# The second cross-attention's outputs on 32-column strips with one addition, and the next context's float16 copy on ScalarE instead of VectorE

## The chip, the cores and the metric

The kernel runs on one core of a Trainium2 chip. The metric is the device time in microseconds (us); lower is better. The engines are named as in the profile: PE is TensorE's matrix unit and PEld its weight loads, DVE is VectorE, ACT is ScalarE, POOL is GpSimd, SP is SyncE, which here only issues DMAs.

## The reference

Two layers of a perceiver-like block on 32 batches of 32 tokens (width 512): in each layer a cross-attention to a context of 257 rows (width 384), a second attention, and a mixture of experts. The change is in layer 1's cross-attention, which has 16 heads of 32:

```python
q = _split_heads(x @ Wq + bq)          # x: [32 batches, 32 tokens, 512]
k = _split_heads(y @ Wk + bk)          # y: the context, [32, 257, 384]
v = _split_heads(y @ Wv + bv)
scores = jnp.einsum('bhqd,bhkd->bhqk', q, k) * scale
weights = jax.nn.softmax(scores, axis=-1)
out = jnp.einsum('bhqk,bhkd->bhqd', weights, v)   # what the strips compute
out = out.transpose(0, 2, 1, 3).reshape(x.shape[0], x.shape[1], D_ATT)
return out @ Wo + bo
```

## The kernel before

The program is six stages with a barrier of all engines between them: `latents`, `cross0`, `middle`, `cross1`, `poly`, `experts`. The change is in `cross1` alone, which walks over the 32 batches. Every product is made of float16 pairs: a number is kept as a high and a low half, and a product is three matmuls (high by high, high by low, low by high), issued by the helper `product` (L106, L107, L108).

Each engine has its own queue, written out in order, and semaphores join them. `walk` calls `body(b, ...)` for each batch. The batches overlap by one: the body of batch b makes the keys and values of b and finishes the attention of b-1. Its order on each engine is:

- PE: `scores(b-1)` (L1971: 48 matmuls on 32x32 tiles of the array, result `dpS`), `keys(b)` (36 matmuls into `dpK`), `values(b)` first half (9 matmuls into `dpO`), `turn_probs(b-1)` (9 transposes of the probabilities `dpr`, L1980 and L1982), `values(b)` second half (9 into `dpV`), `outputs(b-1)` (24 matmuls into `dpO`, then 4 of L1995 for the last key and its tail).
- DVE: `softmax_max(b-1)` (L1803, then `dnm` L1805), `high(b+1)` (L1786, the float16 copy of the next context `ctxin` into `LT`), `softmax_scale(b-1)` twice (L1810, L1813), `key_low(b)` (L1792), `value_low` first half (L1798), `probs_low(b-1)` (L1821 twice, L1823), in every second batch `next_low` (L1829, a weight of the next stage), `value_low` second half, `out_sum(b-1)` (L1836).
- ACT: `exps(b-1)` (L1895), `key_high(b)` (L1884), `value_high` first half (L1889), `probs_high(b-1)` (L1901, L1903), `value_high` second half, in every second batch `next_high` (L1907), `out_high(b-1)` (L1912).
- POOL: `gather_key(b)`, `low(b+1)` (L1756, the low half of the next context, which waits for `high`), `out_low(b-1)` (L1767).
- SP: the loads of the context two batches ahead, of the small tail `v3`, and of the next stage's weights.

`outputs` computes, for each group k of four heads, the values of all four heads against the probabilities of all four: a result of 128 rows by 4 x 32 columns in `pO`, of which only the four diagonal 32x32 blocks are wanted. `out_sum` picks these blocks with four additions of 32x128 and adds the bias. In the trace the tile LT[0] has the name `KL` and LT[1] the name `dLT`; `dvb` are the values, `dPT` the turned probabilities, `dPTt` the turned tail, `dzo` the sum.

Of the kernel before, what the change touches and what calls it, by code (L numbers as in the profile page):

```python
# [24 lines left out]
ALU = mybir.AluOpType  # L25
ACT = mybir.ActivationFunctionType
# [3 lines left out]
P = 128  # L30
# [1651 lines left out]
def cross1(st):  # L1682
# [8 lines left out]
    with ExitStack() as c:  # L1691
# [17 lines left out]
        pVs = (pO[:, :, :].rearrange("p g n -> p (g n)"), pV[:, :])  # L1709
        block = c.enter_context(nc.Block())  # L1710
        hl = lambda t, *ix: (t[(slice(None), 0, *ix)], t[(slice(None), 1, *ix)])
        by_head = lambda k: pO[:, k, :].rearrange("p (j q) -> p j q", j=BPT)
        W5, cols5 = st["W5"], st["W5cols"]
        at5 = [sum(cols5[:n]) for n in range(len(cols5))]
        raw5 = [*st["W5in"][0:12], *st["W5in"][0:2], st["W5in"][12]]
# [32 lines left out]
        @block.gpsimd  # L1748
        def _(pool):
            sig.begin(pool, "d_olo", "d_xlo")  # L1750
            for u in range(2):
                pool.memset(v3[u][:, :], 0.0).then_inc(sig["d_const"], 1)

            def low(b, u):
                pool.wait_ge(sig["d_xhi"], b + 1)
                pool.tensor_tensor(LT[u][:, 1, :, :], xT[u][:, :, :], LT[u][:, 0, :, :], ALU.subtract).then_inc(sig["d_xlo"], 1)  # L1756

            def gather_key(b, u):
                if not isinstance(b, int) or b >= 2:
                    pool.wait_ge(sig["d_s"], b - 1)  # L1760
                pool.tensor_copy(khat[u][:, :, :, FULL:SC], K1R[:, :, :, ds(b, 1)]).then_inc(sig["d_kr"], 1)

            def out_low(b):
                pool.wait_ge(sig["d_ohi"], b + 1)
                sig.passed(pool, "pool")
                dst = XT[:, :, :, ds(b * S, S)]
                pool.tensor_tensor(dst[:, 1, :, :], zo[:, :, :], dst[:, 0, :, :], ALU.subtract).then_inc(sig["d_olo"], 1)  # L1767

            def body(b, u, prev, nxt):
                gather_key(b, u)  # L1770
                if nxt:
                    low(b + 1, 1 - u)
                if prev:
                    out_low(b - 1)

            walk(pool, body, None, lambda: out_low(B - 1))

        @block.vector
        def _(dve):
            sig.begin(dve, "d_klo", "d_vlo", "d_z", "d_xhi")  # L1780

            def high(b, u):
                dve.wait_ge(kept[f"d_x{u}"], 8 * b + (16 - 8 * u))
                if not isinstance(b, int) or b >= 2:
                    dve.wait_ge(sig["d_v"], 2 * b - 2)
                dve.tensor_copy(LT[u][:, 0, :, :], xT[u][:, :, :]).then_inc(sig["d_xhi"], 1)  # L1786

            def key_low(b, u, half):
                for m in (2 * half, 2 * half + 1):
# [41 lines left out]
            def out_sum(b):  # L1831
                dve.wait_ge(sig["d_o"], b + 1)
                dve.wait_ge(sig["d_olo"], b + STARTS["d_olo"])
                for j in range(BPT):
                    r = slice(j * S, (j + 1) * S)
                    dve.tensor_tensor(zo[r, :, :], pO[r, :, r],  # L1836
                                      vecs[r, VAT["bv1"]:VAT["bv1"] + CK].unsqueeze(2).broadcast_to([S, CK, S]), ALU.add)\
                       .then_inc(sig["d_z"], 1)

            def body(b, u, prev, nxt):  # L1840
                if prev:
                    softmax_max(b - 1)
                if nxt:
                    high(b + 1, 1 - u)
                if prev:
                    softmax_scale(b - 1, 0)
                    softmax_scale(b - 1, 1)
                key_low(b, u, 0)
                key_low(b, u, 1)
                value_low(2 * b, u, 0)  # L1850
                if prev:
                    probs_low(b - 1, 0)
                    probs_low(b - 1, 1)
                if b % 2 and b >= 3:
                    next_low((b - 3) // 2)
                value_low(2 * b + 1, u, 1)
                if prev:
                    out_sum(b - 1)
# [16 lines left out]

        @block.scalar
        def _(act):
            sig.begin(act, "d_exp")

            def key_high(b, u):  # L1880
                for m in range(CK):
                    if m % 2 == 0:
                        act.wait_ge(sig["d_k"], 2 * b + m // 2 + 1)
                    act.activation(khat[u][:, 0, m, 0:FULL], pK[m // 2][:, (m % 2) * FULL:(m % 2 + 1) * FULL], ACT.Identity,  # L1884
                                   bias=vecs16[:, VAT["bk1"] + m:VAT["bk1"] + m + 1]).then_inc(sig["d_khi"], 1)

            def value_high(q, u, i):
                act.wait_ge(sig["d_v"], q + 1)
                act.activation(vb[u][:, i, 0, :], pVs[i], ACT.Copy, scale=1.0 / WS).then_inc(sig["d_vhi"], 1)  # L1889

            def exps(b):
                act.wait_ge(sig["d_nm"], b + 1)
                act.wait_ge(sig["d_pt"], 2 * b + STARTS["d_pt"])
                for g in range(G):
                    act.activation(pr[:, g, :], pS[:, g, 0:SC], ACT.Exp, bias=nm[:, g:g + 1], scale=SCALE,  # L1895
                                   accum_out=rsum[:, g:g + 1]).then_inc(sig["d_exp"], 1)

            def probs_high(b, half):
                act.wait_ge(sig["d_pt"], 2 * b + half + 1 + STARTS["d_pt"])
                gs = slice(2 * half, 2 * half + 2)  # L1900
                act.activation(PT[:, 0, gs, :], pS[:, gs, 0:2 * P], ACT.Copy).then_inc(sig["d_pthi"], 1)  # L1901
                if half:
                    act.activation(PTt[:, :], pS[0:3 * G, G - 1, 2 * P:3 * P], ACT.Copy).then_inc(sig["d_pthi"], 1)  # L1903

            def next_high(n):
                act.wait_ge(kept[f"w5_in{n}"], 16)
                act.activation(W5[:, 0, at5[n]:at5[n] + cols5[n]], raw5[n], ACT.Copy, scale=WS).then_inc(sig["d_w5hi"], 1)  # L1907

            def out_high(b):
                act.wait_ge(sig["d_z"], BPT * b + BPT + STARTS["d_z"])  # L1910
                sig.passed(act, "act")
                act.activation(XT[:, 0, :, ds(b * S, S)], zo[:, :, :], ACT.Copy).then_inc(sig["d_ohi"], 1)  # L1912

            def body(b, u, prev, nxt):
                if prev:
                    exps(b - 1)
                key_high(b, u)
                value_high(2 * b, u, 0)
                if prev:
                    probs_high(b - 1, 0)  # L1920
                    probs_high(b - 1, 1)
                value_high(2 * b + 1, u, 1)
                if b % 2 == 0 and b >= 2:
                    next_high((b - 2) // 2)
                if prev:
                    out_high(b - 1)

            def after():
                exps(B - 1)
                probs_high(B - 1, 0)  # L1930
                probs_high(B - 1, 1)
                out_high(B - 1)

            walk(act, body, None, after)

        @block.tensor
        def _(pe):
# [13 lines left out]
            def values(b, u, i):  # L1951
                if i == 0:
                    if not isinstance(b, int) or b:
                        pe.wait_ge(sig["d_vlo"], 2 * b - 1 + STARTS["d_vlo"])
                        pe.wait_ge(sig["d_z"], BPT * b - BPT + STARTS["d_z"])
                else:
                    pe.wait_ge(sig["d_vlo"], 2 * b + STARTS["d_vlo"])
                for k in range(XK):
# [26 lines left out]
            def outputs(b, u, nxt=1):  # L1985
                pe.wait_ge(sig["d_vlo"], 2 * b + 2 + nxt + STARTS["d_vlo"])
                pe.wait_ge(sig[f"d_v3_{u}"], 32 * b + (64 - 32 * u))
                pe.wait_ge(sig["d_ptlo"], 3 * b + 3)
                for k in range(CK):
                    fs = slice(k * P, (k + 1) * P)  # L1990
                    for i in range(2):
                        cs = slice(i * P + k * S, i * P + (k + 1) * S)
                        product(pe, by_head(k), (vb[u][:, i, 0, fs], vb[u][:, i, 1, fs]), hl(PT, slice(0, G), cs), k == 0 and i == 0, False, True)
                for k in range(CK):
                    m = pe.matmul(by_head(k), v3[u][:, k * P:(k + 1) * P], PTt[:, k * S:(k + 1) * S].unsqueeze(1).broadcast_to([3 * G, BPT, S]),  # L1995
                                  start=False, stop=k == CK - 1, skip_group_check=True)
                m.then_inc(sig["d_o"], 1)

            def body(b, u, prev, nxt):
# [10 lines left out]
            def after():  # L2010
                scores(B - 1, (B - 1) % 2)
                turn_probs(B - 1)
                pe.wait_ge(sig["d_z"], BPT * (B - 1) + STARTS["d_z"])
                outputs(B - 1, (B - 1) % 2, 0)

            walk(pe, body, None, after)
# [914 lines left out]
```

## Time and profile before

| | |
|---|---|
| median of 3 runs | 1756.78 us (1755.2 to 1763.71) |
| the profiled execution, its own time | 1754.3 us |
| span from its first to its last instruction | 1752.5 us |
| mean granted TensorE clock | 0.948 of full speed |
| cross1's own span in the trace | from about 719 us to 1108 us |
| PE busy in it | 369.25 of 389 us |
| DVE, ACT, POOL busy in it | 320.53, 206.88, 70.88 us |

A row of a group gives line, engine, operation, what is written and read, the shape and the count, then the busy time and the mean duration in ns, and the idle time ahead of it with what ended it. In a timeline the first two numbers are start and duration in us; rows with a count are merged, and their duration runs from the first start to the last end. A shape such as 128*32 in front of a matmul's operands is the part of the array that it uses, rows by columns.

### The profile page before, as it was taken

The page shows a single profiled execution, that of the slowest core. Times are in us where ns is not written, and L with a number is a line of the kernel's source. Part 1 is how long each engine was busy: PE and PEld are TensorE (multiplying, and loading weights), DVE is VectorE, ACT ScalarE, POOL GpSimd, SP SyncE. Part 2 cuts the span into 40 slices and gives each one's busy share as a digit, 9 for nine tenths or more (in the row PEclk, how much of TensorE's full clock was granted, in tenths as well). Part 3 has the DMA queues.
Part 4 walks back from the last instruction along what each step waited for, and adds up shares of the span by engine and source line. Part 5 has one row for each costly group of instructions (what it writes and reads, how often), then busy time and mean ns, then how long its engine had stood idle before and what let it go on. Part 6 is the DMA issues. An engine that isn't in the chain of part 4 may idle for free. (4 is left out here: it accounts for less than half of the span.)

```text
span 1752.5 us, 44762 instructions
## 1 busy us (share of the span) xinstructions
PE 1522.9 (87%) x17727; PEld 1063.3 (61%) x17727; DVE 1238.2 (71%) x2855; ACT 905.8 (52%) x1954; POOL 678.2 (39%) x792
## 2 busy tenths in 40 slices
PE   6967999999947997799999999699992699989997
PEld 3534666666635775567766776345551578778876
DVE  7858989998846887588888888377775754454441
ACT  5546777777633443355555555133333465555552
POOL 4547777777610210212211211245552323323332
PEclk9979999999979998899999999799995799999999
DMA  6121111111140000022211110300001775565512
GB/s 231 42 64 32 34 47 47 47 47 47 35 175 1 2 2 1 31 86 86 70 57 38 39 31 18 152 1 14 14 14 66 244 218 146 149 183 158 135 33 71
DMA packets 51301, 127.43 MB, mean 73 GB/s; under 512 B 8144, under 2 KB 20784, under 8 KB 51041
## 3 DMA queue, kind: packets, MB, share of 16 engines
q1 hardware_dynamic: 46066, 112.64, 19.7%
q0 software_dynamic: 5008, 11.64, 3.4%
q8 instruction: 157, 2.57, 0.6%
q14 instruction: 70, 0.57, 0.1%
HBM read 110.83 MB, written 15.68 MB: 72 GB/s over the span
## 5 line engine op out<-in xcount | busy, mean ns | idle before, releaser
L106 PE MATMUL e_pGU<-XT,WB 128*128 128x128 f16 x1344 | 232.3, 222 | 14.2 <-issue 9.0
L108 PE MATMUL e_pGU<-XT,WB 128*128 128x128 f16 x1344 | 232.2, 222 | 4.3 <-issue 4.2
L107 PE MATMUL e_pGU<-XT,WB 128*128 128x128 f16 x1344 | 232.2, 222 | 0.0
L2613 DVE SCALAR_TENSOR_TENSOR WB<-raw,WB 128x1024 f16<-128x1024 f32 x96 | 116.2, 1231 | 79.7 <-ACT WB L2764 79.7
L106 PEld LDWEIGHTS e_pGU<-XT,WB 128*128 128x128 f16 x1344 | 133.6, 99 | 21.2 <-issue 18.8
L108 PEld LDWEIGHTS e_pGU<-XT,WB 128*128 128x128 f16 x1344 | 133.7, 99 | 3.2 <-issue 3.2
L107 PEld LDWEIGHTS e_pGU<-XT,WB 128*128 128x128 f16 x1344 | 133.6, 99 | 1.5
L1767 POOL TENSOR_TENSOR XT<-dzo,XT 128x128 f16<-128x128 f32 x32 | 13.7, 428 | 282.8 <-ACT XT L1912 282.8
L2594 POOL TENSOR_TENSOR XT<-e_mf,XT 128x256 f16<-128x256 f32 x84 | 59.1, 704 | 165.4 <-ACT XT L2778 165.4
L715 POOL TENSOR_TENSOR crn<-css,mhalf 128x8 f32<-128x8 f32 x64 | 112.0, 1750 | 5.3
L2764 ACT ACTIVATE WB<-raw 128x1024 f16<-128x1024 f32 x96 | 97.9, 1044 | 14.7 <-PE e_pY L108 13.7
L2731 DVE SCALAR_TENSOR_TENSOR e_mf<-e_pGU,e_sg 128x256 f32<-128x256 f32 x84 | 35.4, 421 | 84.1 <-ACT e_sg L2776 80.4
L1895 ACT ACTIVATE dpr<-dpS,dnm 128x257 f32<-128x257 f32 x128 | 59.1, 474 | 35.3 <-DVE dnm L1805 35.3
L106 PE MATMUL cpP<-cPT,raw 128*128 128x128 f16 x384 | 69.1, 222 | 8.1 <-DVE raw L810 2.3
L106 PE MATMUL cpK<-W,cLT 128*128 128x512 f16 x192 | 74.3, 387 | 1.0 <-POOL cLT L704 1.0
L107 PE MATMUL cpK<-W,cLT 128*128 128x512 f16 x192 | 73.8, 384 | 0.0
L108 PE MATMUL cpK<-W,cLT 128*128 128x512 f16 x192 | 73.8, 384 | 0.0
L923 ACT ACTIVATE probs<-cpS,cnm 128x289 f32<-128x289 f32 x64 | 31.6, 499 | 78.3 <-DVE cnm L782 78.3
L2778 ACT ACTIVATE XT<-e_mf 128x256 f16<-128x256 f32 x84 | 35.0, 417 | 70.8 <-DVE e_mf L2731 70.8
L108 PE MATMUL cpP<-cPT,raw 128*128 128x128 f16 x384 | 68.4, 220 | 0.0
L107 PE MATMUL cpP<-cPT,raw 128*128 128x128 f16 x384 | 68.4, 220 | 0.0
L2776 ACT ACTIVATE e_sg<-e_pGU 128x256 f32<-128x256 f32 x84 | 31.8, 378 | 63.1 <-PE e_pGU L108 62.4
(571 smaller groups left out, 5500.9 us busy)
## 6 DMA issues: line engine op xcount, KB each, us to landing
raw<-in_WE SPq DMA_DIRECT2D x96, 512.0 KB, 5.8
raw<-in_W SPq DMA_DIRECT2D x37, 512.0 KB, 4.6
ctxin<-in_ctx SPq DMA_DIRECT2D x32, 384.0 KB, 3.5
ctxin<-in_ctxT SPq DMA_DIRECT2D x32, 384.0 KB
cv<-vlat SPq DMA_DIRECT2D x32, 96.0 KB
X<-in_x SPq DMA_DIRECT2D x8, 256.0 KB, 8.5
vlat<-vl SPq DMA_DIRECT2D x8, 256.0 KB, 2.0
dv<-vrem SPq DMA_DIRECT2D x128, 0.8 KB
```

The source lines that it names most:

```text
L106: pe.matmul(out, lh, rh, start=first, stop=False, skip_group_check=shared)
L107: pe.matmul(out, lh, rl, start=False, stop=False, skip_group_check=shared)
L108: return pe.matmul(out, ll, rh, start=False, stop=last, skip_group_check=shared)
L715: pool.tensor_tensor(rn[i][:, :], ss[i][:, :], mhalf[:, 0:H0], ALU.pow).then_inc(sig[f"c0_rn{i}"], 1)
L923: act.activation(pr[:, g, :], pS[:, g, 0:KEYS], ACT.Exp, bias=nm[:, g:g + 1], scale=1.0, accum_out=rsum[:, g:g + 1]).then_inc(sig["c0_exp" ...
L1895: act.activation(pr[:, g, :], pS[:, g, 0:SC], ACT.Exp, bias=nm[:, g:g + 1], scale=SCALE, accum_out=rsum[:, g:g + 1]).then_inc(sig["d_exp"], 1)
L2594: pool.tensor_tensor(mT[:, 1, 2 * g:2 * g + 2, :], mf[g % 2][:, :].rearrange("p (a n) -> p a n", a=2), mT[:, 0, 2 * g:2 * g + 2, :], ALU.s ...
L2613: dve.scalar_tensor_tensor(WB[w][:, 1, a], ring[n][:, :], WS, WB[w][:, 0, a], ALU.mult, ALU.subtract)\
L2731: dve.scalar_tensor_tensor(mf[g % 2][:, :], pGU[g % 2][:, 2 * T:4 * T], 1.0 / WS, sg[g % 2][:, :], ALU.mult, ALU.mult)\
L2764: act.activation(WB[w][:, 0, a], ring[n][:, :], ACT.Copy, scale=WS).then_inc(sig["e_whi"], 1)
L2776: act.activation(sg[g % 2][:, :], pGU[g % 2][:, 0:2 * T], ACT.Silu, scale=1.0 / WS).then_inc(sig["e_sg"], 1)
L2778: act.activation(mT[:, 0, 2 * g:2 * g + 2, :], mf[g % 2][:, :].rearrange("p (a n) -> p a n", a=2), ACT.Copy)\
```

## The change

`outputs` no longer makes the unwanted blocks. Each head's 32 columns of values are loaded alone as weights into one of the four 32-column strips of the array (strip j is head j of the group), and only that head's 32 columns of probabilities are sent through. This gives 96 matmuls of 32 columns by 32 where there were 24 of 128 by 128, and 16 where there were 4 for the tail. The results of all 16 heads lie side by side in 128 columns, so `out_sum` is one addition of 128x128. The 96 matmuls wait only for the second `d_ptlo` of the batch, the 16 for the third.

`high(b+1)` moves from DVE, where it stood behind `softmax_max`, to ACT, where it stands ahead of the exponentials. `low(b+1)` on POOL now waits as well until the scaled probabilities of b-1 are complete (`d_pr`).

```diff
             def low(b, u):
                 pool.wait_ge(sig["d_xhi"], b + 1)
+                if b >= 2:
+                    pool.wait_ge(sig["d_pr"], (G + 1) * (b - 1))
...
             def out_sum(b):
                 dve.wait_ge(sig["d_o"], b + 1)
                 dve.wait_ge(sig["d_olo"], b + STARTS["d_olo"])
-                for j in range(BPT):
-                    r = slice(j * S, (j + 1) * S)
-                    dve.tensor_tensor(zo[r, :, :], pO[r, :, r],
-                                      vecs[r, VAT["bv1"]:VAT["bv1"] + CK].unsqueeze(2).broadcast_to([S, CK, S]), ALU.add)\
-                       .then_inc(sig["d_z"], 1)
+                dve.tensor_tensor(zo[:, :, :], pOut, vecs[:, VAT["bv1"]:VAT["bv1"] + CK].unsqueeze(2).broadcast_to([P, CK, S]), ALU.add)\
+                   .then_inc(sig["d_z"], 1)
...
+            def high(b, u):
+                act.wait_ge(kept[f"d_x{u}"], 8 * b + (16 - 8 * u))
+                if b >= 2:
+                    act.wait_ge(sig["d_v"], 2 * b - 2)
+                act.activation(LT[u][:, 0, :, :], xT[u][:, :, :], ACT.Copy).then_inc(sig["d_xhi"], 1)
...
             def outputs(b, u, nxt=1):
                 pe.wait_ge(sig["d_vlo"], 2 * b + 2 + nxt + STARTS["d_vlo"])
                 pe.wait_ge(sig[f"d_v3_{u}"], 32 * b + (64 - 32 * u))
+                pe.wait_ge(sig["d_ptlo"], 3 * b + 2)
+                for i in range(2):
+                    for n, (a, w) in enumerate(((0, 0), (0, 1), (1, 0))):
+                        for k in range(CK):
+                            for j in range(BPT):
+                                h = slice((k * BPT + j) * HD1, (k * BPT + j + 1) * HD1)
+                                pe.matmul(pOut[j * HD1:(j + 1) * HD1, k, :], vb[u][:, i, a, h], PT[:, w, j, i * P + k * S:i * P + (k + 1) * S],
+                                          start=i == 0 and n == 0 and k == 0, stop=False, skip_group_check=True)
                 pe.wait_ge(sig["d_ptlo"], 3 * b + 3)
                 for k in range(CK):
-                    fs = slice(k * P, (k + 1) * P)
-                    for i in range(2):
-                        cs = slice(i * P + k * S, i * P + (k + 1) * S)
-                        product(pe, by_head(k), (vb[u][:, i, 0, fs], vb[u][:, i, 1, fs]), hl(PT, slice(0, G), cs), k == 0 and i == 0, False, True)
-                for k in range(CK):
-                    m = pe.matmul(by_head(k), v3[u][:, k * P:(k + 1) * P], PTt[:, k * S:(k + 1) * S].unsqueeze(1).broadcast_to([3 * G, BPT, S]),
-                                  start=False, stop=k == CK - 1, skip_group_check=True)
+                    for j in range(BPT):
+                        h = slice((k * BPT + j) * HD1, (k * BPT + j + 1) * HD1)
+                        m = pe.matmul(pOut[j * HD1:(j + 1) * HD1, k, :], v3[u][:, h], PTt[:, k * S:(k + 1) * S],
+                                      start=False, stop=True, skip_group_check=True)
                 m.then_inc(sig["d_o"], 1)
```

On PE, the end of one batch's body before (the last three matmuls of `values`, the first three of the 24, the last of them, the tail, and the next body's `scores`):

```order
5135 L106 MATMUL dpV<-W,KL 128x512
5136 L107 MATMUL dpV<-W,KL 128x512
5137 L108 MATMUL dpV<-W,KL 128x512
5138 L106 MATMUL dpO<-dPT,dvb 128x128
5139 L107 MATMUL dpO<-dPT,dvb 128x128
5140 L108 MATMUL dpO<-dPT,dvb 128x128
...
5161 L108 MATMUL dpO<-dPT,dvb 128x128
5162 L1995 MATMUL dpO<-dPTt,dv_1 128x128 x4
5163 L1971 MATMUL dpS<-dk,XT 32x257 x48
5164 L106 MATMUL dpK<-dLT,W 128x256
```

and the same place in the changed kernel:

```order
4928 L106 MATMUL dpV<-W,KL 128x512
4929 L107 MATMUL dpV<-W,KL 128x512
4930 L108 MATMUL dpV<-W,KL 128x512
4931 L1992 MATMUL dpO<-dPT,dvb 32x32 x96
4932 L1998 MATMUL dpO<-dPTt,dv_1 32x32 x16
4933 L1969 MATMUL dpS<-dk,XT 32x257 x48
4934 L106 MATMUL dpK<-dLT,W 128x256
```

The 28 matmuls between `values` and `scores` have become 112 small ones; nothing else has moved on PE.

On DVE, before, from the additions of one batch to the first scaling of the next batch's probabilities:

```order
1204 L1836 TENSOR_TENSOR dzo<-dpO,vecs 32x128 x4
1205 L1803 TENSOR_REDUCE dmx<-dpS 128x4
1206 L1805 TENSOR_SCALAR dnm<-dmx 128x4
1207 L1786 CAST dLT<-ctxin 128x768
1208 L1810 RECIPROCAL drinv<-drsum 128x2
1209 L1813 TENSOR_SCALAR dpr<-dpr,drinv 128x256 x2
```

and in the changed kernel:

```order
1198 L1830 TENSOR_TENSOR dzo<-dpO,vecs 128x128
1199 L1799 TENSOR_REDUCE dmx<-dpS 128x4
1200 L1801 TENSOR_SCALAR dnm<-dmx 128x4
1201 L1806 RECIPROCAL drinv<-drsum 128x2
1202 L1809 TENSOR_SCALAR dpr<-dpr,drinv 128x256 x2
```

Three additions and the copy are gone from this stretch. The copy now stands on ACT between the output's copy and the exponentials, where there was nothing (changed kernel):

```order
738 L1902 ACTIVATE XT<-dzo 128x4x32
739 L1908 ACTIVATE KL<-ctxin 128x768
740 L1885 ACTIVATE dpr,drsum<-dpS,dnm 128x257 x4
741 L1874 ACTIVATE dk<-dpK,vecs 128x256 x4
742 L1879 ACTIVATE dvb<-dpO 128x512
```

## Rows read from the trace of the kernel before

**Rows 1.** The profile's page, busy time of each engine:

```profile
PE 1522.9 (87%) x17727; PEld 1063.3 (61%) x17727; DVE 1238.2 (71%) x2855; ACT 905.8 (52%) x1954; POOL 678.2 (39%) x792
```

**Rows 2.** PE's waits within cross1: waiter, releaser, total us, times, longest:

```profile
PE dpO L106 <- DVE dPTt L1823: 13.0, 31, 1.9
```

**Rows 3.** Timeline of PE, first and last scores of cross1:

```profile
730.20 0.71 PE L1971 MATMUL dpS<-dk,XT 32*32 32x257 f16 x48
...
1093.73 0.71 PE L1971 MATMUL dpS<-dk,XT 32*32 32x257 f16 x48
```

**Rows 4.** Timeline of PE, one batch from its last values to the next scores:

```profile
868.39 0.38 PE L108 MATMUL dpV<-W,KL 128*128 128x512 f16 x1
869.14 0.22 PE L106 MATMUL dpO<-dPT,dvb 128*128 128x128 f16 x1 [0.36 <-DVE dPTt L1823]
...
870.42 0.22 PE L108 MATMUL dpO<-dPT,dvb 128*128 128x128 f16 x1
870.57 0.39 PE L1995 MATMUL dpO<-dPTt,dv 12*128 12x128 f16 x4
870.89 0.71 PE L1971 MATMUL dpS<-dk,XT 32*32 32x257 f16 x48
```

**Rows 5.** Timeline of DVE in the same batch, and the additions behind it:

```profile
861.88 0.56 DVE L1786 CAST dLT<-ctxin 128x768 f16<-128x768 f32 x1
863.27 1.32 DVE L1813 TENSOR_SCALAR dpr<-dpr,drinv 128x256 f32<-128x256 f32 x2
...
864.69 0.62 DVE L1813 TENSOR_SCALAR dpr<-dpr,drinv 128x256 f32<-128x256 f32 x2
...
866.87 0.68 DVE L1798 SCALAR_TENSOR_TENSOR dvb<-dpO,dvb 128x512 f16<-128x512 f32 x1
867.47 1.28 DVE L1821 TENSOR_TENSOR dPT<-dpS,dPT 128x512 f16<-128x512 f32 x2
868.67 0.33 DVE L1823 SCALAR_TENSOR_TENSOR dPTt<-dPTt,dthird,dpS 12x128 f16<-12x128 f16 x1
871.00 1.24 DVE L1836 TENSOR_TENSOR dzo<-dpO,vecs 32x128 f32<-32x128 f32 x4 [0.87 <-PE dpO L1995]
```

**Rows 6.** Timeline of POOL, SP and ACT in the same batch and behind it:

```profile
862.53 1.65 POOL L1756 TENSOR_TENSOR dLT<-ctxin,dLT 128x768 f16<-128x768 f32 x1 [0.82 <-DVE dLT L1786]
862.68 0.43 SPq L1722 DMA_DIRECT2D ctxin<-in_ctxT  x1
...
865.89 0.60 ACT L1889 ACTIVATE dvb<-dpO 128x512 f16<-128x512 f32 x1 [0.48 <-PE dpO L108]
...
872.36 0.31 ACT L1912 ACTIVATE XT<-dzo 128x128 f16<-128x128 f32 x1 [2.01 <-DVE dzo L1836]
873.74 0.48 ACT L1895 ACTIVATE dpr<-dpS,dnm 128x257 f32<-128x257 f32 x1 [1.07 <-DVE dnm L1805]
```

**Rows 7.** Instructions of L1107 and L1971: duration ns minimum/median/maximum, first and last start:

```profile
L1107 PE MATMUL cpO<-cPTt,cv x256: 177/183/234, 193.3 to 503.8; 99*64 99x32 f16 x128
L1971 PE MATMUL dpS<-dk,XT x1536: 265/277/280, 730.2 to 1094.2; 32*32 32x257 f16 x192
```

**Rows 8.** Timeline of PE in cross0, matmuls on two 64-column strips:

```profile
192.70 0.69 PE L1096 MATMUL cpO<-raw,cWg 128*64 128x128 f16 x18
...
193.35 0.28 PE L1107 MATMUL cpO<-cPTt,cv 99*64 99x32 f16 x8
```

**Rows 9.** Timeline of PE in poly, matmuls on four 32-column strips:

```profile
1261.27 0.26 PE L106 MATMUL pl_bO<-pl_pat,pl_v 128*32 128x128 f16 x4
...
1261.89 0.25 PE L108 MATMUL pl_bO<-pl_pat,pl_v 128*32 128x128 f16 x4
```

**Rows 10.** Group of ACT in cross1:

```profile
L1907 ACT ACTIVATE W<-raw 128x1024 f16<-128x1024 f32 x14 | 14.7, 1049 | 0.0
```

**Rows 11.** Timeline of the last batch's outputs and additions:

```profile
1102.72 0.26 PE L106 MATMUL dpO<-dPT,dvb 128*128 128x128 f16 x1 [1.89 <-DVE dPTt L1823]
...
1106.00 1.24 DVE L1836 TENSOR_TENSOR dzo<-dpO,vecs 32x128 f32<-32x128 f32 x4 [3.43 <-PE dpO L1995]
```

More of the change, by code:

```diff
@@ L1711, in cross1 @@
         hl = lambda t, *ix: (t[(slice(None), 0, *ix)], t[(slice(None), 1, *ix)])
-        by_head = lambda k: pO[:, k, :].rearrange("p (j q) -> p j q", j=BPT)
+        pOut = pO[:, 0, :].rearrange("p (k q) -> p k q", k=CK)
         W5, cols5 = st["W5"], st["W5cols"]
@@ L1779, in _ @@
         def _(dve):
[L1780 to L1786, printed above, removed]
+            sig.begin(dve, "d_klo", "d_vlo", "d_z")
             def key_low(b, u, half):
@@ L1842, in body @@
                     softmax_max(b - 1)
-                if nxt:
-                    high(b + 1, 1 - u)
-                if prev:
                     softmax_scale(b - 1, 0)
@@ L1877, in _ @@
         def _(act):
-            sig.begin(act, "d_exp")
+            sig.begin(act, "d_exp", "d_xhi")
             def key_high(b, u):
@@ L1909, in out_high @@
             def out_high(b):
-                act.wait_ge(sig["d_z"], BPT * b + BPT + STARTS["d_z"])
+                act.wait_ge(sig["d_z"], b + 1 + STARTS["d_z"])
                 sig.passed(act, "act")
                 act.activation(XT[:, 0, :, ds(b * S, S)], zo[:, :, :], ACT.Copy).then_inc(sig["d_ohi"], 1)
+            def high(b, u):
[3 more added lines that the diff above has]
+                act.activation(LT[u][:, 0, :, :], xT[u][:, :, :], ACT.Copy).then_inc(sig["d_xhi"], 1)
             def body(b, u, prev, nxt):
+                if nxt:
+                    high(b + 1, 1 - u)
                 if prev:
@@ L1954, in values @@
                         pe.wait_ge(sig["d_vlo"], 2 * b - 1 + STARTS["d_vlo"])
-                        pe.wait_ge(sig["d_z"], BPT * b - BPT + STARTS["d_z"])
+                        pe.wait_ge(sig["d_z"], b - 1 + STARTS["d_z"])
                 else:
@@ L2012, in after @@
                 turn_probs(B - 1)
-                pe.wait_ge(sig["d_z"], BPT * (B - 1) + STARTS["d_z"])
+                pe.wait_ge(sig["d_z"], B - 1 + STARTS["d_z"])
                 outputs(B - 1, (B - 1) % 2, 0)
```

## The prediction, made before the changed kernel had run

> **What bounds the kernel now.** I read the page's busy times first: PE is busy for 87% of the span, DVE for 71%, ACT for 52% [rows 1]. That is an average over six stages, so the stage with the change is read alone. In cross1 the table above has PE busy for 369 of 389 us, and the list of PE's waits has a single repeated entry: the first matmul of `outputs` waits for `dPTt` of L1823, 13.0 us in 31 times [rows 2]. So cross1 goes at PE's pace, plus one short wait in each batch. The reader is to see that PE's queue is the clock here: from the first scores at 730.20 us to the last at 1093.73 there are 31 intervals, 11.73 us each [rows 3], and each contains one `outputs`. What shortens the piece between the last `values` and the next `scores`, or starts it earlier, is paid back 31 times. What only frees DVE or ACT is worth nothing unless PE's wait goes with it.
>
> The timeline of one batch gives the piece: the last matmul of `values` starts at 868.39, `outputs` at 869.14, its 24th matmul at 870.42, the four of the tail at 870.57, `scores` at 870.89 [rows 4]. So `outputs` takes 1.75 us from its first start to the start of `scores`.
>
> **The wait ahead of `outputs`.** `dPTt` ends at 868.67 + 0.33 = 869.00 and PE starts 0.14 us later [rows 4, 5]. Three things are different afterwards. First, 96 of the matmuls need only the second L1821, which ends at 867.47 + 1.28 = 868.75 [rows 5]. Second, DVE comes to this work earlier. The first `value_low` starts at 866.87, although its input from ACT was complete at 865.89 + 0.60 = 866.49 [rows 5, 6]: DVE was still at the keys. DVE loses three of four additions, 3 x 1.24/4 = 0.93 us, and the copy, 0.56 us [rows 5]. It also loses a collision: the first pair of scalings took 1.32 us while POOL's subtraction L1756 ran from 862.53 to 864.18, the second pair 0.62 us [rows 5, 6]. That POOL instruction is now held until the scalings are over. So DVE reaches `value_low` with over half a microsecond to spare and starts it when ACT is done, at about 866.54, or 0.33 us earlier. The second L1821 then ends at 868.42, and PE may start at 868.56. Third, PE itself: the last matmul of `values`, 512 columns wide, leaves room for the next at 868.39 + 0.22 = 868.61 (four times the pitch of 128 columns, 0.056, worked out next), and the strips are another tiling of the array. What such a switch costs can be read where the tail follows the 24: the start comes 0.15 us behind the last one's, where the pitch is (870.42 - 869.14)/23 = 0.056 [rows 4], so 0.09 us more. Start of `outputs`: 868.61 + 0.09 = 868.70 in place of 869.14, a gain of **0.44 us**. PE then waits no longer for DVE, with 0.14 us to spare, the tightest place of the new schedule.
>
> **The 96 and the 16 small matmuls.** No row shows this exact shape, so it is bounded. Within one strip, two-strip matmuls of 32 columns have eight starts in 0.28 - 0.183 = 0.10 us, two strips at a time [rows 7, 8]; that is a start every 14 ns, or one round of both strips in about 28 to 30 ns. Four strips side by side at once are shown in poly: four matmuls start within 0.26 - 0.22 = 0.04 us, and the twelve rounds of 48 matmuls go at (1261.89 - 1261.27)/11 = 0.056 us, the pace of 128 columns in each strip [rows 9]. So the strips run beside each other, and the lower bound for 32 columns is a round of four in 30 ns: 24 rounds, 0.72 us. The feed of PE's queue gives the value that I take: 48 `scores` start within 0.71 - 0.277 = 0.43 us, 9.2 ns each [rows 4, 7]. 96 at 9.2 ns are 0.88 us. The upper bound for working strips is 14 ns for each matmul whatever the strip: 1.34 us.
>
> The tail follows behind the switch to 12 rows: 0.12 us more with what the last one still needs. Its 16 matmuls are 0.15 us at 9.2 ns, and the `scores` use the same 32x32 tiling, so the second switch, 870.57 to 870.89 now, goes. Sum: 0.88 + 0.12 + 0.15 = 1.15 us against 1.75, a gain of **0.60 us**. At the lower bound it would be 0.79, at the upper 0.08.
>
> The Trainium skill speaks against this reading. "TensorE: Matmul & The Clock Gate", section "Wait — 56ns, not 53.3ns?", states that starts never come closer than about 25 ns however few the columns. By it 112 matmuls would take 2.8 us, and each batch would be 0.7 us longer than now, 1780 us in all. The 9.2 ns between `scores` contradict it across tiles of the array; within one strip the 30 ns of a round agree with it.
>
> **The copy on ACT** is costed at nothing. By its own copies of 512 elements in 0.60 us and 1024 in 1.05 us one of 768 takes 0.83 us [rows 6, 10]. Now ACT ends L1912 at 872.67 and waits 1.07 us for `dnm` [rows 6]. Counted from the start of `scores`, the one addition ends at 0.42 us, L1912 at about 0.8, the copy at 1.6. The maximum can start when `scores` are over, at 0.8 in place of 1.38, so the exponentials start at 2.25 in place of 2.85 (873.74 - 870.89). The copy has 1.45 us and needs 0.83. Its input is loaded long before: SP issues that load at 862.68 [rows 6], 8 us ahead. Without this cover each 0.1 us would push the exponentials, whose own reserve is about 1.5 us, so PE would still not see it. POOL's subtraction moves to about 5 us behind `scores` and ends at 6.8; the keys that need it come at 11. Behind it on POOL stands only `out_low`, of the next batch.
>
> With PE at 10.7 us a batch, DVE needs 320.5/32 = 10.0 less 0.93, 0.56 and 0.70, that is 7.8, and ACT 206.9/32 = 6.5 and 0.83, that is 7.3. Neither becomes the bound.
>
> **The sum.** 31 x (0.44 + 0.60) = 32.2 us. The end of the stage has no next batch to hide behind. There `outputs` took 1106.00 - 1102.72 = 3.28 us up to the additions [rows 11], at a lower clock. In the ratio 1.15/1.75 this loses 1.1 us, the additions 0.93, and the earlier maximum 0.6: together 2.6 us. All of it: 34.8 us. Against the profiled execution's own 1754.3 us that is 1719.5; this execution lies 2.5 us below the median, so **1722 us** in measured medians.
>
> **The rivals.**
>
> *Strips at 14 ns for each matmul (0.10).* The two-strip rows show no faster start [rows 8]. The piece then takes 95 x 0.014 + 0.12 + 0.22 = 1.67 us, the gain per batch is 0.44 + 0.08 = 0.52, in all 16 + 2: 1739 us. Against it: two strips may give 14 ns just because each needs 28.
>
> *PE's queue can't be fed (0.06; slower).* Now 48 matmuls in a row are the densest stretch; afterwards 112 + 48 stand behind each other. If the feed behind the first few falls below one matmul in 18 ns, `outputs` takes over 2.19 us (1.75 and the 0.44 of the earlier start) and the kernel gets slower. At the pace of the 18 matmuls of L1096, (0.69 - 0.22)/17 = 28 ns [rows 8], it would be 3.1 + 0.1 us, 1.0 us a batch worse than now: 31 us, 1788 us. Against it: those are 128 columns wide, two at a time, so 56 ns a round is their streaming.
>
> *The gain of the strips is given back by a late wait (0.06).* If L1821 or the copy on ACT runs later than drawn, PE waits again ahead of `outputs` or in front of the transposes, and only part is left: 1742 to 1756 us. For it speaks the thin 0.14 us ahead of `outputs`; against it that a delay there costs only itself.
>
> **How the numbers follow.** My own case, 1712 to 1730 us, has 0.76; it ends below at the 30 ns rounds (31 x 1.23 + 3 = 41 us, 1716) and a little further for a quicker switch. The rivals have 0.10, 0.06 and 0.06, and 0.02 is left for more than I see. The range 1711 to 1742 takes in the first rival. A measurement of this kernel tells about 0.5%, 9 us, from no change: faster than 1748 are the first two cases and half of the third, 0.90; within 0.5% 0.04; slower 0.06.
>
> **What the changed profile would show.** The wait of L1992 for L1819 or L1817 nearly gone; from the first of the 96 to `scores` about 1.15 us; an interval of `scores` of 10.7 us; the first scaling pair in 0.62 us instead of 1.32; ACT's copy at about 0.83 us, complete before `dnm`. I am wrong if the 96 take over 1.3 us, or if `scores`, fed behind them, spread over more than 0.43 us, or if a new wait for DVE or ACT stands in PE's list.

## The result, and the profile after

The changed kernel takes 1751.76 us (median of 8 runs, 1743.24 to 1754.2) against 1756.35 us before in the same measurement; the ratio is 0.9959, 95% interval [0.9943, 0.9974]. It is faster by 0.4%, where 2% was forecast, and it lies outside the stated range. The profiled execution has a span of 1749.6 us.

On the page, DVE has shed 59 us (the copy, three of four additions and shorter scalings) and ACT has gained 24 (the copy). PE has 2,688 matmuls more and is busy a little less [rows 1]. The last row is the queue that brings PE's code; it stood at 157 packets and 2.57 MB:

```profile
PE 1509.0 (86%) x20415; PEld 1049.0 (60%) x20415; DVE 1179.5 (67%) x2728; ACT 929.5 (53%) x1985; POOL 676.9 (39%) x792
...
q8 instruction: 178, 2.92, 0.7%
```

PE's waits in the stage, as in [rows 2] (waiter, releaser, total us, times, longest). The repeated wait for `dPTt` is gone, and four entries that were not there before have come, 14 waits and 24.3 us together:

```profile
PE dpS L1969 <- issue: 19.1, 10, 2.3
...
PE dpS L1978 <- DVE dpr L1809: 3.4, 1, 3.4
...
PE dpK L107 <- issue: 2.3, 2, 1.8
PE dpK L108 <- issue: 1.8, 1, 1.8
PE dpO L1992 <- DVE dPT L1817: 1.6, 1, 1.6
...
PE dpK L106 <- issue: 1.1, 1, 1.1
```

"issue" means that no semaphore in the profile explains the wait: the data that `scores` and `keys` need was there.

The timeline of a batch without a pause answers to [rows 4] to [rows 6]. L1992 are the 96, L1998 the 16, L1969 `scores`, L1908 the copy on ACT, L1809 the scalings, L1817 the probabilities' low halves:

```profile
860.32 0.70 PE L1969 MATMUL dpS<-dk,XT 32*32 32x257 f16 x48
...
861.52 0.83 ACT L1908 ACTIVATE dLT<-ctxin 128x768 f16<-128x768 f32 x1
...
862.56 0.48 ACT L1885 ACTIVATE dpr<-dpS,dnm 128x257 f32<-128x257 f32 x1 [0.21 <-DVE dnm L1801]
...
863.81 0.62 DVE L1809 TENSOR_SCALAR dpr<-dpr,drinv 128x256 f32<-128x256 f32 x2
...
868.27 1.28 DVE L1817 TENSOR_TENSOR dPT<-dpS,dPT 128x512 f16<-128x512 f32 x2
...
869.55 0.38 PE L108 MATMUL dpV<-W,KL 128*128 128x512 f16 x1
869.86 0.93 PE L1992 MATMUL dpO<-dPT,dvb 128*32 128x32 f16 x96
...
870.72 0.27 PE L1998 MATMUL dpO<-dPTt,dv 12*32 12x32 f16 x16
870.84 0.70 PE L1969 MATMUL dpS<-dk,XT 32*32 32x257 f16 x48
```

This batch takes 870.84 - 860.32 = 10.52 us, less than the 10.7 forecast. From the first of the 96 to `scores` it is 0.98 us: the 96 start within 0.93 - 0.184 = 0.75 us (a single one lasts 0.184), 7.8 ns each.

The next interval of `scores` is another matter:

```profile
880.62 0.69 PE L1992 MATMUL dpO<-dPT,dvb 128*32 128x32 f16 x62
...
881.24 0.27 PE L1998 MATMUL dpO<-dPTt,dv 12*32 12x32 f16 x16
881.37 0.44 PE L1969 MATMUL dpS<-dk,XT 32*32 32x257 f16 x27
...
883.81 0.40 PE L1969 MATMUL dpS<-dk,XT 32*32 32x257 f16 x21 [2.00 <-issue]
884.14 0.28 PE L106 MATMUL dpK<-KL,W 128*128 128x256 f16 x1
```

PE stops in the middle of `scores`, after 27 of 48, for over 2 us. The DMA queues in the 0.2 us from 881.2 show what happened at the same moment, a packet of code:

```profile
q8 instruction: 1, 0.02, 37.6%
```

The same holds for all 14 pauses: a packet of this queue starts 2.2 to 2.9 us before PE goes on. The packets themselves take 0.9 to 1.4 us, and PE resumes 1.2 to 1.6 us behind their end.

One such packet is 2.92 MB/178 = 16.4 KB. The change added 5,376 instructions (2,688 matmuls and as many weight loads) and 0.35 MB of code, 65 bytes each. So one packet brings about 256 instructions.

A batch has 450 recorded instructions on PE (223 matmuls, 223 weight loads, 4 waits). If the code is cut every 256 instructions, the cuts move by 450 - 256 = 194 from one batch to the next, and come back after about four. I sorted the 31 intervals between two `scores` by (450 x batch) modulo 256. The table shows every third or so; it is worked out from the start times in the trace. A pause in it is the distance between two starts, 0.27 us (one matmul's duration) more than the idle time that the list of waits gives:

```
450*b mod 256   batch b   interval us   pause us, after which of the batch's matmuls
      0            0         10.53       none
     40           20         10.52       none
     94           15         10.53       none
    118           27         10.53       none
    132            2         10.65       none
    148           10         11.11       0.68, 61st
    164           18         12.44       2.03, 53rd
    180           26         12.84       2.33, 46th
    202            5         12.35       1.88, 35th
    218           13         12.67       2.27, 27th
    242           25         14.37       2.58, 15th
    250           29         12.52       2.04, 11th
```

All 15 batches from 0 to 118 have no pause and take 10.52 to 10.55 us; the two between 118 and 148 take 10.65. Those from 148 on have a pause, 14 in all, and its place moves forward by as many instructions as the cut does (from 148 to 164, 16 instructions, from the 61st matmul to the 53rd).

The two ends of the bad places differ. At one the pause grows step by step: 0.68, 1.33, 2.03 us at 148, 156, 164. At the other it is still 2.04 us at 250 and gone at 8 (batch 4), eight instructions further, which are four wide `values` matmuls or about 0.9 us. Why it ends so suddenly there is not shown.

The 31 intervals sum to 1095.86 - 738.04 = 357.82 us, 31.6 more than 31 x 10.525. The pauses are 28.0 of it.

The rest is the clock, in three of the 31 intervals. Two neighbouring ones, from PE alone (busy us, instructions, granted clock, DMA share, GB/s):

```profile
962.50:973.00 10.50, 10.50 (x237) 1.00 0.13 39
973.00:987.40 14.40, 12.15 (x239) 0.88 0.10 30
```

Behind the pause of 2.5 us in the second, PE stands at the lower of its two levels (1.2 GHz) for a while: the key matmuls start every 0.21 us and from 978.9 us on every 0.11. The interval is 14.4 us, not 13.

### The profile page after: what moved, and what is told of

The parts are those of the page before. It is cut to its first block and busy times, and to the rows that moved or that the text cites. A ratio compares the mean times of both kernels' runs of the same rounds, so it can differ in the third digit from the quotient of the medians.

```text
span 1749.6 us, 50072 instructions
## 1 busy us (share of the span) xinstructions
PE 1509.0 (86%) x20415; PEld 1049.0 (60%) x20415; DVE 1179.5 (67%) x2728; ACT 929.5 (53%) x1985; POOL 676.9 (39%) x792
## 3 DMA queue, kind: packets, MB, share of 16 engines
q8 instruction: 178, 2.92, 0.7%
## 5 line engine op out<-in xcount | busy, mean ns | idle before, releaser
L106 PE MATMUL cpP<-cPT,raw 128*128 128x128 f16 x384 | 71.2, 226 | 8.0 <-DVE raw L810 2.5
L107 PE MATMUL cpP<-cPT,raw 128*128 128x128 f16 x384 | 70.6, 224 | 0.0
L108 PE MATMUL cpP<-cPT,raw 128*128 128x128 f16 x384 | 70.5, 224 | 0.0
```

The lines of the kernel that those rows point to most:

```text
L106: pe.matmul(out, lh, rh, start=first, stop=False, skip_group_check=shared)
L107: pe.matmul(out, lh, rl, start=False, stop=False, skip_group_check=shared)
L108: return pe.matmul(out, ll, rh, start=False, stop=last, skip_group_check=shared)
```

## The experiments

Theory 1: PE uses up a piece of code faster than the next one comes. Its rival, theory 2: the pauses come with the strips or with data transfers, wherever the code is cut. To tell them apart without touching the computation, I changed the number of instructions in the slow part of a batch. A key matmul of 256 columns can be made as two of 128, which gives the same result and costs about 2.5 ns more (0.08 us for 31 of them).

**pad_good.** 31 splits in each batch make 512 instructions, two pieces, so that the cuts stand still; 32 splits in the first batch put them outside `outputs` and `scores`.

```diff
+            def split_keys(b, n):
+                return ((2 if n < 32 else 1) if b == 0 else (2 if n < 31 else 1))
...
-                        i = product(pe, pK[m // 2][...], hl(Wk, k, slice(m * P, (m + 1) * P)), hl(LT[u], k), k == 0, k == XK - 1)
+                        for t, (left, right) in enumerate(((wk[0], lt[0]), (wk[0], lt[1]), (wk[1], lt[0]))):
+                            pieces = split_keys(b, (m * XK + k) * 3 + t)
+                            w = FULL // pieces
+                            for n in range(pieces):
+                                i = pe.matmul(pK[m // 2][:, base + n * w:base + (n + 1) * w], left, right[:, n * w:(n + 1) * w], ...)
```

> The changed kernel, with 32 (first batch) and 31 (later batches) of the 36 key matmuls of 256 columns made as two of 128 columns. PE then has 512 instructions a batch in place of 450, with the same result. Theory 1: the code of PE arrives in pieces of 256 instructions, and the 2 us pauses behind a fetch are PE using up a piece before the next one is there; with 512 instructions a batch the borders of the pieces stand still, here outside the dense stretch of outputs and scores. Then no pause is left, an interval of scores is 10.6 us (10.52 of an undisturbed one and 31 x 2 to 3 ns for the splitting), and the kernel takes about 1722 to 1725 us. Theory 2: the pauses come from the strips or from contention with data transfers, not from where the code's borders fall: 1752 to 1755 us, pauses as before.

Measured: 1720.38 us against 1759.04, ratio 0.978 [0.976, 0.9799], 1.6 us below the range expected. First and last scores:

```profile
731.33 0.44 PE L1977 MATMUL dpS<-dk,XT 32*32 32x257 f16 x32
...
1060.44 0.56 PE L1977 MATMUL dpS<-dk,XT 32*32 32x257 f16 x33
```

31 intervals in 329.11 us, 10.62 each, the median 10.60, and no pause in any. Adding 62 instructions to each batch has made it 0.93 us shorter on average.

**pad_bad.** The same 512, but the cuts moved once by 152 instructions.

```diff
-                return ((2 if n < 32 else 1) if b == 0 else (2 if n < 31 else 1))
+                return ((4) if b == 0 else (2 if n < 31 else 1))
```

> The same, but the 36 key matmuls of the first batch are made as four of 64 columns, which moves the code's borders by 152 instructions once, so that in every batch one piece of 256 instructions holds nothing but outputs and scores. Theory 1: a pause of 1.8 to 3.8 us in every batch, 1780 to 1840 us. Theory 2: within 3 us of the kernel with 32 and 31 split.

Measured: 1813.18 us, ratio 1.0305 [1.0282, 1.0329]. PE's waits in the stage, and one of the batches:

```profile
PE dpS L1977 <- issue: 60.8, 30, 2.5
```

```profile
849.82 0.51 PE L2000 MATMUL dpO<-dPT,dvb 128*32 128x32 f16 x40
850.26 0.27 PE L2006 MATMUL dpO<-dPTt,dv 12*32 12x32 f16 x16
850.39 0.45 PE L1977 MATMUL dpS<-dk,XT 32*32 32x257 f16 x28
852.52 0.40 PE L1977 MATMUL dpS<-dk,XT 32*32 32x257 f16 x20 [1.69 <-issue]
```

After the first interval each has a pause behind the same matmul, the 28th, and here too a packet of code starts 2.2 to 2.9 us before PE goes on, all 30 times. The two kernels do the same work on the same strips and differ only in how the first batch's key matmuls are cut up, yet they lie 93 us apart. Theory 2 is out.

**pad_0.** No splits in the first batch, which puts the cut 19 instructions ahead of the 96.

```diff
-                return ((2 if n < 32 else 1) if b == 0 else (2 if n < 31 else 1))
+                return ((1) if b == 0 else (2 if n < 31 else 1))
```

> The changed kernel with 31 key matmuls split from the second batch on and none in the first, which moves the code's borders by 64 instructions against the kernel with 32 and 31. The piece with the outputs then begins 19 instructions ahead of them, and the next begins 12 instructions into scores. In the changed kernel the batches with the border there had no pause. Theory 1: no pauses, 1720 to 1724 us; the edge lies within 8 instructions, so pauses in all batches (1780 us or more) would show only that the border is reckoned a few instructions wrong. Theory 2, pauses by chance: some of them.

Measured: 1722.77 us, ratio 0.9792 [0.9773, 0.981]; intervals of 10.60 us, no pause. The good positions reach at least to this place.

**pad_before.** The control: the kernel before with the splits of pad_good.

> The kernel before with the same splitting of key matmuls (32 in the first batch, 31 later), outputs and copy as before: a control of what the splitting costs by itself. Theory 1: there are no pauses to remove, so 31 x 0.08 us more, 2 to 3 us slower than before. If the splitting brought something of its own: faster than before by more than 2 us.

Measured: 1759.89 us, ratio 1.0002 [0.9989, 1.0016]. The splitting brings nothing by itself. It doesn't cost the 2 to 3 us expected either (31 intervals in 363.61 us, 363.53 before): its 0.08 us a batch went into PE's wait ahead of `outputs`, which stood at 13.0 us [rows 2]:

```profile
PE dpO L106 <- DVE dPTt L1823: 10.7, 31, 1.9
```

**copy_only.** The kernel before with the copy on ACT and POOL's new wait, outputs and additions as before.

```diff
@@ vector
-                if nxt:
-                    high(b + 1, 1 - u)
@@ scalar
+                if nxt:
+                    high(b + 1, 1 - u)
                 if prev:
                     exps(b - 1)
```

> The kernel before with only the copy moved to ACT and POOL's subtraction held back; outputs and additions as before. PE's code is unchanged, so no pauses. If DVE reaches the last probabilities 0.33 us earlier in each batch: 1746 us. Rival: DVE's four additions still hold the chain, and the time stays at 1754 to 1757 us.

Measured: 1749.44 us, ratio 0.9941 [0.9923, 0.9959], 9.6 us less than the 1759.04 measured beside it (1746 was expected). The forecast mechanism is there, with its size: from 735.03 to 1087.90 us the 31 intervals are 11.38 us each, 0.34 less than before, where 0.33 was worked out. Of PE's repeated waits for `dPTt` one is left, that of the last batch:

```profile
PE dpO L106 <- DVE dPTt L1819: 1.9, 1, 1.9
```

Even so DVE still sets the start of `outputs`; the pause has only become too short for the list. In one batch:

```profile
869.39 0.32 DVE L1819 SCALAR_TENSOR_TENSOR dPTt<-dPTt,dthird,dpS 12x128 f16<-12x128 f16 x1
869.47 0.38 PE L108 MATMUL dpV<-W,KL 128*128 128x512 f16 x1
...
869.86 0.22 PE L106 MATMUL dpO<-dPT,dvb 128*128 128x128 f16 x1
```

`dPTt` ends at 869.71 and PE starts 0.15 us later (0.14 in the kernel before), where without a wait 869.47 + 0.22 would do.

**pad_good_dve.** pad_good with the copy back on DVE and POOL's wait gone.

> The kernel with 32 and 31 split, but the next context's copy back on DVE behind the maximum, and POOL's subtraction without its new wait: strips and one addition alone, without pauses. If the copy's move is worth nothing beside the strips, the time is that of the kernel with the copy on ACT, within 2 us. If DVE's collision with POOL and the copy delay the last probabilities, outputs start 0.1 to 0.3 us later in each batch, 3 to 9 us more.

Measured: 1718.94 us, ratio 0.9773 [0.9752, 0.9794], 329.08 us for the 31 intervals: the same as with the copy on ACT. The scalings are back at 1.32 us, but DVE still waits 0.2 us for ACT ahead of the first `value_low` (0.7 us in pad_good), so the probabilities are not later.

**strips_dve.** The same without splitting.

> The changed kernel with the copy back on DVE and POOL's wait gone: strips and one addition, 450 instructions a batch, no splitting. If the code's borders decide, pauses fall in the same batches as with the copy on ACT, about half of them, and the time is 1750 to 1755 us; undisturbed intervals of 10.52 us. If the copy's place had a share in the pauses, fewer or none: 1718 to 1740 us.

Measured: 1755.15 us, ratio 0.9976 [0.996, 0.9991]. It has 14 pauses, and 357.88 us for the 31 intervals against 357.82 of the changed kernel. The copy's place has no share in the pauses.

**pad_good_4adds.** pad_good with the sum of a batch in four additions of 32x128.

```diff
-                dve.tensor_tensor(zo[:, :, :], pOut, ...)
+                for j in range(BPT):
+                    r = slice(j * S, (j + 1) * S)
+                    dve.tensor_tensor(zo[r, :, :], pOut[r, :, :], ...)
```

> The kernel with 32 and 31 key matmuls split, but the sum of each batch in four additions of 32x128 as before, on the strips' results. If one addition in place of four is hidden behind PE, the time is that with one addition, within 2 us (only the end of the stage, 0.9 us, is open). If DVE's start of the maximum matters, each batch loses up to 0.6 us: 1725 to 1739 us.

Measured: 1725.31 us, ratio 0.9806 [0.9789, 0.9823]. In its trace the intervals sum to 330.90 us, 1.8 more than with one addition, and with the 0.9 at the end of the stage that makes about 3 us. The medians say 5. Both guesses fail: it is more than the 2 us of the first, and 0.06 us a batch, not the 0.6 of the second. The intervals of the two ratios overlap, so more than that the single addition is worth a few microseconds isn't settled.

**spread.** The changed kernel, nothing split, with the first 9 key matmuls between `outputs` and `scores`.

```diff
+                keys(b, u, (0,))
                 if prev:
                     scores(b - 1, 1 - u)
-                keys(b, u)
+                keys(b, u, (1, 2, 3))
```

> The changed kernel, nothing split, but the first 9 of the 36 key matmuls are issued between outputs and scores (their 18 instructions take 1 us). If a pause is what is missing between the time in which 256 instructions are used up and about 2.5 us for the next piece, the dense stretch of 320 instructions now takes 1 us more of work, and each pause is about 1 us shorter or gone; with 31.5 us of excess over 31 batches, in about 14 of them, the kernel gains 14 to 20 us: 1732 to 1738 us. If the pauses are bound to the borders alone, whatever lies between them: within 3 us of the changed kernel.

Measured: 1741.78 us, ratio 0.9906 [0.9885, 0.9927], 10 us better than the changed kernel and 4 short of my range. The 31 intervals take 347.80 us against 357.82, so the gain is there in the traces too. The issue waits:

```profile
PE dpS L1970 <- issue: 11.5, 12, 1.6
```

Most pauses are about 1 us shorter: in batches 5, 17 and 22 they are 1.01 us where 1.88 stood, 1.09 for 2.31, 1.21 for 2.13. Not all are: batch 29 has 1.83 for 2.04, batch 14 has 1.53 for 1.33, and batch 6 has a new one of 0.59. Start to start there are 15 pauses of 17.4 us in place of 14 of 28.0, and the clock falls in none of the intervals. What I had left out is a price in every batch: intervals without a pause are 10.73 us in place of 10.52, since PE now goes from the strips to the full array and back to 32x32 tiles once more. 31 x 0.2 = 6 us. So the pause depends on what lies between two borders, and not on the border alone; the batches that got worse show that this is not the whole account.

## Why the prediction was wrong

**The step that failed** is the feed of PE's queue. The prediction takes it from the `scores` of the kernel before: they "start within 0.71 - 0.277 = 0.43 us, 9.2 ns each", and it uses this pace for the whole dense stretch in all 31 batches. The time that the following code needs to arrive stands in the sum at nothing. The 9.2 ns hold where the code is there already; they say nothing of how fast the next piece comes. 112 matmuls and 48 `scores` with their weight loads are 320 instructions in 1.6 us, more than one piece of 256. That is the rival "PE's queue can't be fed", which had a chance of 0.06. Its sign, `scores` spread over more than 0.43 us, has come. I had its place right and its form wrong: I priced it as a slower pace in every batch, to 28 ns a matmul. It is a pause of about 2 us where a whole piece falls into the dense stretch, a shorter one where only part of it does, and nothing elsewhere. In the changed kernel this hits 14 of 31 batches and, with what the clock adds, takes 31.6 us from a gain of 31 x (11.73 - 10.52) = 37 us.

The Trainium skill, "Runtime: NRT & Kernel Launch", section "Instruction fetch mechanics", states that code comes in blocks of 16 KiB, 256 instructions, and that crossing a border is mostly hidden. The packets of 16.4 KB agree with the first. The second holds here for the kernel before and fails for the dense stretch by up to 2.6 us a time.

**The wait ahead of `outputs`: right.** The last `values` matmul starts at 869.55 and the 96 at 869.86, 0.31 us behind, as forecast (0.22 and 0.09). The scalings take 0.62 us, not 1.32. The spare time between the second L1817 and the 96 is 869.86 - 869.55 - 0.14 = 0.17 us (0.14 forecast). Only the shares were not separable as I had them. The copy's move alone gives 0.34 us a batch (copy_only), yet beside the strips and their one addition it gives nothing (pad_good_dve), because with one addition DVE reaches `value_low` ahead of ACT wherever the copy stands.

**The small matmuls: too dear.** 7.8 ns each for the 96, so 0.98 us for the piece where 1.15 was summed; the strips do run beside each other. The interval is 10.52 us, 0.17 below the forecast. The floor of about 25 ns between starts that the Trainium skill states ("TensorE: Matmul & The Clock Gate", section "Wait — 56ns, not 53.3ns?") would have meant 2.8 us for the piece; across strips the trace contradicts it with 7.8 ns, and within one strip, 31 ns a round, it agrees.

**The copy on ACT: right in price and effect.** 0.83 us, complete before `dnm`. What was left of the cover was 0.21 us in the batch shown and 0.41 in the next, not 0.6: in the first the addition starts 0.6 us behind `scores`, behind the last `value_low`, where I had put it at 0.1. The third rival, a late wait, didn't come.

**The sum: right without the pauses.** Forecast were 32.2 us in the 31 intervals and 34.8 in all. pad_good, which has the change and no pause, has 363.53 - 329.11 = 34.4 us less in the 31 intervals and takes 1759.04 - 1720.38 = 38.7 us less in all. The forecast of 1722 us described this kernel, not the one that was measured. That it comes so close is in part luck: the small matmuls were 31 x 0.17 = 5.3 us too dear, and the splitting, which the forecast doesn't have, costs 2.5.

## What to carry to other kernels

Where matmuls become four times as many with a quarter of the columns, count the instructions of the dense stretch against the size of one fetched piece of code, 256 here, and the time in which they are used up against the fetch (here PE went on 2.2 to 2.9 us after a packet's start). An "issue" wait in the middle of a group of equal instructions, beside a packet on the instruction queue, is the sign. It can be cured without touching the work: bring the instructions of a loop body to a multiple of a piece and put the cuts where the engine is slow (here 62 instructions more a batch, 31 us less in all), or put slow matmuls between dense groups.

## What was not expected of the hardware

- A pause for code is 1.9 to 2.7 us from start to start where nearly all of 256 instructions of PE fall into the dense stretch, though the code packet itself is on the DMA for only 0.9 to 1.4 us.
- The pause can cost twice: behind it PE's granted clock fell in some batches, in 3 of the 14 of the changed kernel, to 0.88 in the mean over the interval. In pad_bad 16 of the 30 intervals with a pause are 14.0 to 14.6 us, the others 12.4 to 13.0.
- On four 32-column strips matmuls of 32 columns start every 7.8 ns, one round of four in 31 ns.
